# Mixture-of-experts output sums: gather, add on VectorE and scatter plainly, in place of an accumulating scatter

## What was changed

The accumulating scatter goes, in all 80 chunks. Each chunk now gathers the sums of its tokens into SBUF (`load_sums`), VectorE adds result times gate to them from PSUM (`add_result`, for what ScalarE did), and a plain indirect scatter writes them back (`store_sums`). Within one expert no token occurs twice, so a chunk's gather waits only for its own buffer; an expert's first chunk waits until everything of the expert before is stored, and its addition comes two steps later in VectorE's order. Layer 1's sums are the output tensor itself, so the copy and the special last expert go. Empty slots have an index out of bounds, which the DMA skips. The row gather of chunk q+4 is issued before the result of q is waited for, and the copy of the next expert's mask is made at the third chunk in place of the last. The cast of the gelu product to its high part moves from VectorE to ScalarE; ScalarE and VectorE do the high and low part one step later than before.

```diff
-    sums = [nc.dram_tensor(f"token_sums{n}", (TOKENS + P, D), F32, kind="Internal").ap() for n in range(2)]
+    sums = [nc.dram_tensor("token_sums", (TOKENS, D), F32, kind="Internal").ap(), out.rearrange("b l d -> (b l) d")]
...
         @block.sync
-            sp.dma_start(out_flat.rearrange("(a r) d -> a (r d)", a=4 * P),
-                         sums[1][0:TOKENS, :].rearrange("(a r) d -> a (r d)", a=4 * P)).then_inc(out_copied, 16)
-            sp.wait_ge(out_copied, 16)
-            sp.wait_ge(out_stored, 16 * SL * CPE)
...
         @block.gpsimd
-                def store_slots(i, q, sl, last):
-
-                    if sl == 0:
-                        pool.wait_ge(cur_ready, i * 6 + copies[0])
-                        pool.wait_ge(result_copied, i * PAIR + (layer * LAYER_CHUNKS + q + 2 + 1))
-                        pool.wait_ge(slot_stored[(q + 1) % 2], i * (32 * PAIR // 2) + 32 * (layer * LAYER_CHUNKS // 2 + (q - 1) // 2 + 2))
-                    else:
-                        pool.wait_ge(slot_stored[q % 2], i * (32 * PAIR // 2) + 32 * (layer * LAYER_CHUNKS // 2 + q // 2 + 1) + 16)
...
-                        in_=slot_out[q % 2][:, sl, :], in_offset=None, compute_op=ALU.add).then_inc(slot_stored[q % 2], 16)
+                def load_sums(i, q):
+
                     for s in range(SL):
                         n = q % CPE * SL + s
                         nc.gpsimd.indirect_dma_start(
+                            out=sum_rows[q % 2][:, s, :], out_offset=None, in_=sums[layer],
+                            in_offset=bass.IndirectOffsetOnAxis(ap=cur_out[:, q // CPE, n:n + 1], axis=0),
+                            bounds_check=TOKENS - 1, oob_is_err=False).then_inc(sum_loaded[q % 2], 16)
+
+                def store_sums(i, q):
+
                     for s in range(SL):
                         n = q % CPE * SL + s
                         nc.gpsimd.indirect_dma_start(
+                            out=sums[layer], out_offset=bass.IndirectOffsetOnAxis(ap=cur_out[:, q // CPE, n:n + 1], axis=0),
+                            in_=sum_rows[q % 2][:, s, :], in_offset=None,
+                            bounds_check=TOKENS - 1, oob_is_err=False).then_inc(slot_stored[q % 2], 16)
+
+                def rows_free(i, q):
+
+                    pool.wait_ge(slot_stored[q % 2], i * (32 * PAIR // 2) + 32 * (layer * LAYER_CHUNKS // 2 + q // 2 + 1))
+
+                def all_stored_before(i, q):
+
+                    rows_free(i, q)
+                    rows_free(i, q + 1)
...
                 def pair(i, last):
                     for q in range(PAIR):
                         b, j = divmod(q, CPE)
...
-                        if j == 0:
-                            copy_rows(cur_out, rows_out, b, i * 2 + b)
                         if j == 0 and not (last and b == 1):
                             copy_rows(cur_in, rows_in, 1 - b, i * 2 + (b + 1))
-                        if j == CPE - 1 and not (last and b == 1):
+                        if j == 1 and not (last and b == 1):
+                            copy_rows(cur_out, rows_out, 1 - b, i * 2 + (b + 1))
+                        if j == 2 and not (last and b == 1):
                             copy_mask(1 - b, i * 2 + (b + 1))
...
-                            store_slots(i, q, 0, last)
                         if not (last and q + 4 >= PAIR):
+                            pool.wait_ge(cur_ready, i * 6 + copies[0])
+                            pool.sem_inc(pool_step, 1)
                             load_slots(q + 4)
-                            store_slots(i, q, 1, last)
+                        if j == 0:
+                            all_stored_before(i, q)
+                            pool.sem_inc(pool_step, 1)
+                            load_sums(i, q)
+                        if j < CPE - 1:
+                            if j:
+                                rows_free(i, q + 1)
+                                pool.sem_inc(pool_step, 1)
+                            load_sums(i, q + 1)
+                        pool.wait_ge(result_added, i * PAIR + (layer * LAYER_CHUNKS + q + 3))
+                        pool.sem_inc(pool_step, 1)
+                        store_sums(i, q)
...
         ScalarE, experts
+                def hidden_hi(i, s):
+
+                    act_e.wait_ge(hid_done, i * STEPS + (layer * LAYER_STEPS + s + 1))
+                    nc.scalar.copy(m_ring[:, s % 4, HI, :], m_act[:, s % 4, :]).then_inc(hid_hi, 1)
...
                     nc.scalar.activation(m_act[:, s % 4, :], bank[s % 4][:, 0:SW], ACT.Gelu).then_inc(gelu_done, 1)
+                    if not isinstance(i, int) or i or s:
+                        hidden_hi(i, s - 1)
...
-                            ins = nc.scalar.activation(slot_out[q % 2][:, sl, :], bank[4 + q % 2][:, sl * D:(sl + 1) * D],
-                                                       ACT.Identity, scale=slot_gate[:, q % 2, sl:sl + 1])
-                        ins.then_inc(result_copied, 1)
...
         VectorE, experts
                     nc.vector.tensor_tensor(h, h, bank[s % 4][:, SW:2 * SW], ALU.mult).then_inc(hid_done, 1)
-                    dve.wait_ge(hid_done, done)
-                    nc.vector.tensor_copy(m_ring[:, s % 4, HI, :], h).then_inc(hid_hi, 1)
-                    dve.wait_ge(hid_hi, done)
-                    nc.vector.tensor_tensor(m_ring[:, s % 4, LO, :], h, m_ring[:, s % 4, HI, :].bitcast(F32),
-                                            ALU.subtract).then_inc(hid_ready, 1)
+                    if not isinstance(i, int) or i or s:
+                        hidden_lo(i, s - 1)
...
+                def add_result(i, q):
+
+                    dve.wait_ge(second_done, i * STEPS + (layer * LAYER_STEPS + (q + 1) * FT))
+                    dve.wait_ge(sum_loaded[q % 2], i * (32 * PAIR // 2) + 32 * (layer * LAYER_CHUNKS // 2 + q // 2 + 1))
+                    dve.wait_ge(gate_picked, i * PAIR + (layer * LAYER_CHUNKS + q + 1))
                     for sl in range(SL):
                         ins = nc.vector.scalar_tensor_tensor(
+                            sum_rows[q % 2][:, sl, :], bank[4 + q % 2][:, sl * D:(sl + 1) * D], slot_gate[:, q % 2, sl:sl + 1],
+                            sum_rows[q % 2][:, sl, :], ALU.mult, ALU.add)
+                    ins.then_inc(result_added, 1)
+
+                def back(i, s):
+
+                    for q in range(PAIR):
+                        if s == q * FT + (FT + 1 if q % CPE == 0 else FT - 1):
+                            add_result(i, q)
```

More of the change, by code:

```diff
@@ L72, in macaron_kernel @@
     gates_v = xnorm[:, D:DR].rearrange("(t p) k -> p t k", p=P)
-    sums_v = [a[0:TOKENS, :].rearrange("(c t p) d -> c p t d", t=CT, p=P) for a in sums]
+    sums_v = [a.rearrange("(c t p) d -> c p t d", t=CT, p=P) for a in sums]
     with ExitStack() as ctx:
@@ L114, in macaron_kernel @@
         both_gates = sb("both_gates", [P, SL, K])
-        spare_row = sb("spare_row", [P, 1])
         ident = sb("ident", [P, P])
@@ L151, in macaron_kernel @@
         m_act = act[:].rearrange("p a n -> p (a n)")[:, 0:4 * SW].rearrange("p (a n) -> p a n", a=4)
-        zeros = sqsum[:].rearrange("p a n -> p (a n)")
         by_expert = sq[:, 0, 0:E * T].rearrange("p (e t) -> p e t", e=E)
@@ L159, in macaron_kernel @@
         slot_in = [rows[:, SL * b:SL * (b + 1), :] for b in range(IN_BUFS)]
-        slot_out = [io[:, SL * b:SL * (b + 1), :] for b in range(2)]
+        sum_rows = [io[:, SL * b:SL * (b + 1), :] for b in range(2)]
         val_raw = rows[:].rearrange("p a d -> p (a d)")[:, 0:ST * D].rearrange("p (s d) -> p s d", s=ST)
@@ L190, in macaron_kernel @@
         sums_stored = sem("sums_stored")
-        out_copied, final_done = sem("out_copied"), sem("final_done")
-        final_loaded = [sem(f"final_loaded{j}") for j in range(CPE)]
+        sum_loaded = [sem(f"sum_loaded{b}") for b in range(2)]
         keyT_psum, keyT_hi, keyT_ready, val_ready = sem("keyT_psum"), sem("keyT_hi"), sem("keyT_ready"), sem("val_ready")
@@ L199, in macaron_kernel @@
             sem("first_done"), sem("gelu_done"), sem("hid_done"), sem("hid_hi"), sem("hid_ready"), sem("second_done"))
-        result_copied = sem("result_copied")
+        result_added = sem("result_added")
         atp_done, axT_hi, axT_ready = sem("atp_done"), sem("axT_hi"), sem("axT_ready")
@@ L205, in macaron_kernel @@
             sem("sq_done"), sem("sq_added"), sem("sumsq_done"), sem("msq_ready"), sem("norm_ready"), sem("att_added"))
-        out_stored = sem("out_stored")
         def xnT_of(r):
@@ L214, in xn_slot @@
             return r % XN if r < CH else 2 + r % 2
-        def final_rows(j):
-            return xn[:].rearrange("p a t d -> p (a t) d")[:, SL * j:SL * (j + 1), 0:D]
         def marks_count(layer, k):
@@ L237, in store_xn @@
                 if r == 0:
-                    sp.wait_ge(zeros_ready, 2)
+                    sp.wait_ge(zeros_ready, 1)
                 sp.wait_ge(xn_ready, r + 1)
@@ L287, in _ @@
             for b in range(2):
```

(100 more changed lines are left out.)

1 line of the change is left out of this document (removed).

## What the kernel has to compute

```python
x = x + 0.5 * ffn(layernorm(x))        # layer 0
x = x + attn(layernorm(x))
x = x + 0.5 * ffn(layernorm(x))        # layer 1
# x: (8, 512, 256) float32, 4096 tokens of 256

# ffn: E=8 experts, K=2 choices, F=512, capacity C = ceil(2*4096/8*1.25) = 1280
top_vals, top_idx = top_k(softmax(x @ Wg), 2)          # gates: kept ones, renormalised
inp = slots[expert, place < C]                          # a token has up to two slots
a, g = split(inp @ W_in[e])                             # 256 -> 2*512
out_e = (gelu(a) * g) @ W_out[e]                        # 512 -> 256
y[token] = sum over its two slots of gate * out_e[slot]

# attn: g = gelu(x @ keys.T), 1024 keys; w = g / norm(g) * sqrt(1024); w @ values
```

## The kernel as it stood

| | |
|---|---|
| median of three runs | 1224.74 us |
| the profiled execution's own time, and its span | 1218.88 us, 1217.1 us |
| TensorE matmul, weight load busy | 1034.8 us (85%), 994.8 us (82%) |
| VectorE, ScalarE, GpSimd busy | 741.1, 477.0, 621.7 us |
| accumulating scatters | 150, 244.7 us busy on GpSimd |
| granted TensorE clock, mean | 0.925 of full speed |

### Profiler output for the unedited kernel

The page is one execution under the profiler, slowest core; times in us unless marked ns, Lnnn a source line. Parts: engine busy times, 40 slices in busy tenths (PEclk is TensorE's granted clock), DMA queues, the critical chain, the costliest instruction groups (busy, mean ns, idle before and its releaser), DMA issues. The chain is left out here.

```text
span 1217.1 us, 22151 instructions
## 1 busy us (share of the span) xinstructions
PE 1034.8 (85%) x7922; PEld 994.8 (82%) x7922; DVE 741.1 (61%) x2232; ACT 477.0 (39%) x994; POOL 621.7 (51%) x579
## 2 busy tenths in 40 slices
PE   4655998999999999269999997479999999898936
PEld 3644998999899999258999996279999999898936
DVE  4987765666567565135566656766666656565624
ACT  4532433333334332147777775233333334233201
POOL 3446555655556555325444443565554555555543
PEclk9956999999899999769999999579999999999969
DMA  9603344344343433250111111045354343443461
GB/s 333 191 22 89 46 101 105 62 105 105 56 107 66 92 59 51 30 190 18 36 36 53 36 36 53 18 101 111 54 102 102 56 104 61 94 104 53 57 187 33
DMA packets 75894, 100.90 MB, mean 83 GB/s; under 512 B 16042, under 2 KB 65962, under 8 KB 75680
## 3 DMA queue, kind: packets, MB, share of 16 engines
q0 software_dynamic: 30944, 47.09, 22.5%
q1 hardware_dynamic: 44864, 52.64, 13.3%
HBM read 66.51 MB, written 42.40 MB: 89 GB/s over the span
## 5 line engine op out<-in xcount | busy, mean ns | idle before, releaser
L612 PE MATMUL bank<-xT,w_hl 128*128 128x256 f32 x3840 | 525.3, 287 | 5.3 <-DVE xT L1076 2.8
L612 PEld LDWEIGHTS bank<-xT,w_hl 128*128 128x128 f32 x3840 | 488.7, 194 | 6.5 <-DVE xT L1076 3.6
L431 POOL DMA_INDIRECT token_sums<-io,cur_out x150 | 244.7, 1631 | 290.0 <-DMA token_sums<-io,cur_out 211.6
L817 ACT ACTIVATE act<-bank 128x256 f32<-128x256 f32 x320 | 122.9, 384 | 523.0 <-PE bank L612 523.0
L628 PE MATMUL bank<-w_hl,m_ring 128*128 128x256 f32 x1920 | 284.7, 285 | 23.0 <-DVE m_ring L1112 20.8
L1108 DVE TENSOR_TENSOR act<-act,bank 128x256 f32<-128x256 f32 x320 | 134.7, 421 | 239.5 <-ACT act L817 239.3
L628 PEld LDWEIGHTS bank<-w_hl,m_ring 128*128 128x128 f32 x1920 | 255.2, 193 | 24.1 <-DVE m_ring L1112 21.4
L385 POOL DMA_INDIRECT rows<-normed_tokens,cur_in x160 | 164.1, 1026 | 49.0 <-issue 48.2
L1112 DVE TENSOR_TENSOR m_ring<-act,m_ring 128x256 fp32r<-128x256 f32 x320 | 136.6, 427 | 10.9
L524 POOL TENSOR_TENSOR sqsum<-sqsum,sq 128x512 f32<-128x512 f32 x56 | 72.6, 1297 | 91.9 <-ACT sq L904 91.8
L1110 DVE CAST m_ring<-act 128x256 fp32r<-128x256 f32 x320 | 100.4, 314 | 11.0
(11 more groups left out here) (133 smaller groups left out, 950.4 us busy)
## 6 DMA issues: line engine op xcount, KB each, us to landing
w_raw<-in_L_ffn_W_in SPq DMA_DIRECT2D x16, 1024.0 KB
normed_tokens<-xn SPq DMA_DIRECT2D x16, 516.0 KB, 3.8
w_raw<-in_L_ffn_W_out SPq DMA_DIRECT2D x16, 512.0 KB
x<-in_L_attn_inputs SPq DMA_DIRECT2D x8, 512.0 KB, 7.9
x<-token_sums SPq DMA_DIRECT2D x8, 512.0 KB, 7.4
token_sums<-x SPq DMA_DIRECT2D x8, 512.0 KB, 2.9
rows<-normed_tokens,cur_in POOLq DMA_INDIRECT x160
token_sums<-io,cur_out POOLq DMA_INDIRECT x150, 3.8
```

What stands on the lines that cost most here:

```text
L431: nc.gpsimd.indirect_dma_start(out=sums[layer], out_offset=bass.IndirectOffsetOnAxis(ap=cur_out[:, q // CPE, n:n + 1], axis=0), in_=slot_o ...
L612: mm = nc.tensor.matmul(bank[s % 4][:, half * SW:(half + 1) * SW], w_in_hl[:, (q // CPE) % 2, a, kt, f0:f0 + P], xT[:, q % 2, c, kt, 0:SW] ...
L817: nc.scalar.activation(m_act[:, s % 4, :], bank[s % 4][:, 0:SW], ACT.Gelu).then_inc(gelu_done, 1)
```

## Measured

The edit saved 4.7% of the run time.

The kernel after takes 1168.06 us (median of 4 runs, 1166.08 to 1169.92) against 1225.61 us before in the same comparison: ratio 0.953, 95% interval 0.9489 to 0.9571, or 57.6 us less. Repeated later beside the kernel before on one chip it was 0.9538 (0.952 to 0.9556). The forecast was 1173 us. The profiled execution of before (1218.88 us) was one of its fastest, so the two profiles differ by less than the medians: the spans are 1217.1 and 1168.2 us, 48.9 us apart.

A forecast was written before the change was run, and what follows sets the result against it. TensorE was taken to bound the expert stages, with GpSimd close behind. Gains of 28 us within the layers, 21 us for the output copy and 3 us at layer 0's end, 52 us off 1224.7, gave 1173 us, range 1158 to 1196.

The forecast's parts named there:

- GpSimd, close behind TensorE: Expert stages: a GpSimd chunk takes about 9.4 us against TensorE's 9.3, so a disturbance reaches TensorE and isn't made up.
- The new chunk: GpSimd's chunk after the change: six plain issues, 7.8 us, and some 0.5 us of copies, 8.3 us, under TensorE's 9.3.
- The 28 us from TensorE's idle time within the layers: Expert chunks of both layers, about 740 us: TensorE's idle 5% should mostly go, taken as 4%, 28 us.
- The earlier gathers of rows: Expert chunks: row gathers are issued earlier too, named beside the 28 us gain without a size of their own.
- The output copy at 21 us: Output copy: it vanishes with the 20 us that TensorE stood behind it and a lowered clock, 21 us.
- The 3 us for the end of layer 0: End of layer 0: the ordered halves of the scatters there give 3 us more.
- the forecast of 52 us: Whole kernel: sum of the forecast gains, 52 us off 1224.7 us, giving 1173 us.
- The step's delay of the high and low part: Expert steps: delaying the low part uses up latency that fronts running ahead should cover; no cost in the likeliest case.
- the 1 us of margin: Expert steps: estimated margin with which fronts running ahead should cover the low part's delay, about 1 us.
- The way to slower: Expert's first chunk: store, land, gather, land within some 12 us, estimated 10.5; slower by over 1% had chance 0.03.
- the forecast's bad case: Expert starts: a 17 us chain stalls VectorE 5 us at each of 16 experts and holds TensorE, 1281 us.

## Looking back

### Why the prediction was right, and where its terms were not

**The main cause is the order that was lifted.** In the kernel before, each half of a chunk's result waited until the half before it had landed, so that GpSimd needed 9.3 us for a chunk against TensorE's 9.1 us, and couldn't make up a disturbance. With that wait taken away between the halves of one expert (where no token occurs twice), and accumulating scatters and output copy kept, the kernel took 1161.0 us against 1216.7 us on one chip: a ratio of 0.9537, where the whole change gave 0.9538. GpSimd then works 6.2 us for a chunk and waits for the rest. That kernel also skips empty slots by a bound; a kernel that has the bound with the order kept, and the output written directly, stayed within 4 us of the kernel before in each layer's chunks (the copy's interval left out) and took 1200.4 us.

**That GpSimd, close behind TensorE, was the thing to relieve** was right. Its chunk was forecast at 9.4 us and was 9.3. TensorE's I had put at about 9.3, from a busy share over a whole window; the undisturbed interval between two chunks is 9.1 us. The new chunk was forecast at 8.3 us, under TensorE's; in the window from 880 to 1000 us of the kernel after, GpSimd is busy 82.6 us in what is 13.2 chunks of 9.1 us, 6.3 us a chunk, and with six gaps of 0.3 us that makes 8.1 us.

**The 28 us from TensorE's idle time within the layers** were too many for this kernel: the traces show 12.2 us (3.2 in layer 0, 9.0 in layer 1). The mechanism holds, and 30 to 36 us were to be had, which the kernel with the free halves took. The rest was given back. The gather for an expert's last chunk waits until its buffer is stored (14 of GpSimd's 18 waits for stores, 44.5 of 53.6 us), VectorE waits for the gathered sums (22 times, 41.5 us in all), and TensorE for the low part behind it in VectorE's order. TensorE's waits for rows, 26.1 us before, became 14.8 us for the low part.

**The earlier gathers of rows**, which the forecast put on the side of the gain, are not shown to help: in the kernel before, with the scatters still ordered, issuing them and the mask copy early made it 2.6% slower (1254.1 against 1222.3 us on one chip). With free halves no run tried them apart.

**The output copy at 21 us** was right in the trace: the interval it stood in lost 20.9 us. But not all of it was the copy's: with the halves free and the copy kept, 7.7 us of it were gone already. The copy waits until the sums are stored, and with less queued ahead it was issued 5.4 us before TensorE stood still, and not 2.0 us after. Its removal by itself, with the scatters still ordered, gave 16.4 us, since some 8 us of backlog then stood at the kernel's end; with the halves free it gave 12.7 us, where the stall was 13.2. A stall that sits behind a backlog is partly the backlog's.

**The 3 us for the end of layer 0** failed as a size, and it is the worst one: 15.5 us. I counted one chunk's ordered landings. The trace had two chunks queued: TensorE's last matmul ended at 496.2 us and the last scatter was issued at 512.9 us. I had written myself that a disturbance isn't made up, and did not follow it to where it is paid. That the forecast of 52 us came close to the 48.9 us of the two spans is luck: a term 16 us too large met one 12.5 us too small. The two terms measure one thing, how far GpSimd lags, taken in the stage or at its end.

**The step's delay of the high and low part, forecast at no cost,** seems to cost a little: with the cast back on VectorE the ratio to the kernel before was 0.9501 against 0.9538, intervals that just meet. Where VectorE waits for gathered sums, the 1 us of margin that I estimated is not enough: TensorE waited up to 2.3 us for the low part there.

**The way to slower**, store, land, gather and land at an expert's start, was real and small. I had 10.5 us for it against some 12 us of room. Where VectorE doesn't wait, 13.0 us lie between the two additions, and at 12 of the 16 experts it waited all the same, up to 3.6 us and 25.2 us in all. The sum lacked the gathers of rows that GpSimd issues on the way: at one expert the last store was issued by 983.1 us, the gather of sums began at 986.9, after two gathers of rows, and the addition at 991.1. TensorE waited behind these additions 6 times, 7.9 us in all; the forecast's bad case had 5 us at all 16 experts and no gain beside it.

The Trainium skill (DMA: Bandwidth & Descriptors, "Two DMAs through the same engine are not ordered") says that the engine that issues a dependent DMA should first wait on the earlier one's completion semaphore. The halves freed here have no token in common, so neither depends on the other, and dropping their wait was worth 4.6%. The same page ("Rules for kernel authors") says that another DMA's write to the same bytes is lost if it lands between an accumulate's read and its write. That is what the wait at an expert's start guards against in the kernels that accumulate; no run left it out.

### What to carry to other kernels

Before replacing an ordered read-modify-write by something else, ask what the order protects; here only the border between experts needed it, and freeing the rest was a smaller edit than gather, add and scatter, and 1.1% better in its best form (with the output written directly). Look for a queue that is slightly slower than the engine it follows: its lag shows only as small waits within the stage (26.1 us over both layers here) and much of it is paid at the stage's end (15.5 us), so compare the last matmul's end with the last store's landing. A wait put into an in-order engine (VectorE's addition, ScalarE's copy) holds everything behind it, and moving an issue earlier in one queue can bring such a wait on, as with the gathers of rows put ahead of an ordered scatter.

### What the runs showed of the hardware

An accumulating indirect scatter of 128 rows of 1 KB took 1.6 us of GpSimd to issue and a plain one 1.0 to 1.1 us, with a median of 3.8 us from issue to landing for the first and 2.4 us for the ten plain ones at the end of the kernel before. Beside the output copy a gather took up to 14.0 us to land. After the 20 us stall behind that copy TensorE was granted less than full speed for a while; the windows of the kernel before, at the stall and after it:

```profile
1168.00:1179.00 11.00, 0.00 (x0) 0.00 (x0) 1.64 (x5) 0.00 (x0) 0.00 (x0) 0.50 0.72 238
1179.00:1190.00 11.00, 10.66 (x78) 10.66 (x79) 7.82 (x23) 1.63 (x4) 8.46 (x9) 0.85 0.34 87
```

The granted clock was 0.50 (1.2 GHz) while TensorE ran nothing, and 0.85 on average over the next 11 us, so part of these at either of the two levels, 1.2 and 2.4 GHz. Layer 0 keeps two intervals of 12.7 and 12.4 us even with free halves, ten chunks apart, with waits of 1.3 to 1.8 us, for most of which the trace names no releaser; layer 1, with the same code, has none. No run looked into that.
